# Router matmuls with rows as the stationary operand, and projections turned over four PSUM banks

## The edit

The router's 512 rows become the stationary operand, in four tiles of 128. The high and low router weights lie side by side as 16 moving columns. For each row tile and each of two depth chunks there is one matmul with the high rows against all 16 columns and one with the low rows against the high 8. The result has rows on partitions at once, so ScalarE's copy and the four transposes are gone; VectorE adds the two halves with a copy and an addition. In the first stage the q/k, index and value units go round four banks, the two of `hp` and the two of `tp`, and the waits are changed to match.

```diff
-        rp = bank("rp", [P, GR])
-        rt = bank("rt", [P, RT, E])
-        vo = rp[:].rearrange("p (c n) -> p c n", c=DC)
+        rt = bank("rt", [P, RT, 2 * E])
+        vo = bank("vo", [P, DC, D])
+        units = [hp[:, 0, :], hp[:, 1, :], tp[:, 0, :], tp[:, 1, :]]
+        UNIT_I, UNIT_IK, UNIT_V = NQK, NQK + DC, NQK + DC + 1
+        def unit(n):
+            return units[n % len(units)]
...
+            def router():
+                for r in range(RT):
+                    rs_ = slice(r * P, (r + 1) * P)
+                    for c in range(DC):
+                        pe.matmul(rt[:, r, :], xTh[:, c, rs_], w.wr[:, c, :], start=(c == 0), stop=False)
+                        ins = pe.matmul(rt[:, r, 0:E], xTl[:, c, rs_], w.wr[:, c, 0:E], start=False, stop=(c == DC - 1))
+                ins.then_inc(rt_done, 1)
...
-                for c in range(DC):
-                    ins = three(rp[0:E, :], (w.wrh[:, c, :], w.wrl[:, c, :]), (xTh[:, c, :], xTl[:, c, :]),
-                                c == 0, c == DC - 1)
-                ins.then_inc(router_done, 1)
+                router()
...
-                    if f == 2:
-                        for r in range(RT):
-                            ins = pe.transpose(rt[:, r, :], rs[:, r * P:(r + 1) * P], w.ident[0:E, 0:E])
-                        ins.then_inc(rt_done, 1)
...
             def project_qk(g, n):
-                if n >= 2:
-                    pe.wait_ge(qk_read, g * NQK + n - 1)
+                if n == 2 and (not isinstance(g, int) or g < NG - 2):
+                    pe.wait_ge(xTl_set, (g + 3) * DC)
...
             def project_i(g):
                 for n in range(DC):
-                    pe.wait_ge(qk_read, g * NQK + 2 + n + 1)
-                    turned(n, n * P, P, w.wiqh, w.wiql).then_inc(i_done, 1)
-                pe.wait_ge(i_read, g * NI + 1)
-                turned(DC, 0, ID, w.wikh, w.wikl).then_inc(i_done, 1)
+                    pe.wait_ge(qk_read, g * NQK + n + 1)
+                    turned(UNIT_I + n, n * P, P, w.wiqh, w.wiql).then_inc(i_done, 1)
+                pe.wait_ge(qk_read, g * NQK + 3)
+                turned(UNIT_IK, 0, ID, w.wikh, w.wikl).then_inc(i_done, 1)
...
             def project_v(g):
                 for r in range(RT):
-                    if r < 2:
-                        pe.wait_ge(i_read, g * NI + 2 + r)
+                    if r == 0:
+                        pe.wait_ge(qk_read, g * NQK + 4)
                     else:
-                        pe.wait_ge(v_read, g * RT + r - 1)
+                        pe.wait_ge(i_read, g * NI + r)
...
-                act.wait_ge(router_done, g + 1)
-                act.activation(rs[:], rp[0:E, :], ACT.Copy).then_inc(rs_set, 1)
...
             def router_max(g):
                 dve.wait_ge(rt_done, g + 1)
-                n = step(dve.reduce_max(rm[:], rt[:], AX.X))
+                n = step(dve.tensor_copy(rl[:], rt[:, :, E:2 * E]))
                 dve.wait_ge(dve_step, n)
-                dve.tensor_tensor(rx[:], rt[:], rm[:].unsqueeze(2).to_broadcast([P, RT, E]),
+                n = step(dve.tensor_tensor(rl[:], rt[:, :, 0:E], rl[:], ALU.add))
+                dve.wait_ge(dve_step, n)
+                n = step(dve.reduce_max(rm[:], rl[:], AX.X))
+                dve.wait_ge(dve_step, n)
+                dve.tensor_tensor(rx[:], rl[:], rm[:].unsqueeze(2).to_broadcast([P, RT, E]),
                                   ALU.subtract).then_inc(rx_set, 1)
```

More of the change, by code:

```diff
@@ L90, in macaron_kernel @@
         w.w2l = sb(outer, nc, "w2l", [P, FC, D], FP32R)
-        w.wrh = sb(outer, nc, "wrh", [P, DC, E], FP32R)
-        w.wrl = sb(outer, nc, "wrl", [P, DC, E], FP32R)
+        w.wr = sb(outer, nc, "wr", [P, DC, 2 * E], FP32R)
         w.b1c = sb(outer, nc, "b1c", [P, FC])
@@ L146, in ffn_project_phase @@
         hl = buf("hl", [P, FC, GR], FP32R)
-        rs = buf("rs", [E, GR])
+        rl = buf("rl", [P, RT, E])
         re = buf("re", [P, RT, E])
@@ L223, in ffn_project_phase @@
         xTl_set = count("xTl_set")
-        router_done = count("router_done")
-        rs_set = count("rs_set")
         rt_done = count("rt_done")
@@ L455, in ffn_up @@
                 if later(g):
-                    pe.wait_ge(rs_set, g)
+                    pe.wait_ge(rx_set, g)
                 else:
                     pe.wait_ge(wr_set, 2)
-                if isinstance(g, int) and g == 1:
-                    pe.wait_ge(vo_copied, DC + 1)
-                for c in range(DC):
-                    ins = three(rp[0:E, :], (w.wrh[:, c, :], w.wrl[:, c, :]), (xTh[:, c, :], xTl[:, c, :]),
-                                c == 0, c == DC - 1)
-                ins.then_inc(router_done, 1)
+                router()
                 for f in range(FC):
@@ L469, in ffn_up @@
                         pe.wait_ge(v_read, (g - 1) * RT)
-                    if f == 2:
-                        pe.wait_ge(rs_set, g + 1)
-                        if later(g):
-                            pe.wait_ge(rx_set, g)
                     if not later(g) and f % (FC // 2) == 0:
@@ L501, in turned @@
                 for c in range(DC):
-                    ins = three(hp[0:m, n % 2, :], (wh[:, c, lo:lo + m], wl[:, c, lo:lo + m]),
+                    ins = three(unit(n)[0:m, :], (wh[:, c, lo:lo + m], wl[:, c, lo:lo + m]),
                                 (yTh[:, c, :], yTl[:, c, :]), c == 0, c == DC - 1)
@@ L512, in project_i @@
                 for n in range(DC):
-                    pe.wait_ge(qk_read, g * NQK + 2 + n + 1)
-                    turned(n, n * P, P, w.wiqh, w.wiql).then_inc(i_done, 1)
-                pe.wait_ge(i_read, g * NI + 1)
-                turned(DC, 0, ID, w.wikh, w.wikl).then_inc(i_done, 1)
+                    pe.wait_ge(qk_read, g * NQK + n + 1)
+                    turned(UNIT_I + n, n * P, P, w.wiqh, w.wiql).then_inc(i_done, 1)
+                pe.wait_ge(qk_read, g * NQK + 3)
+                turned(UNIT_IK, 0, ID, w.wikh, w.wikl).then_inc(i_done, 1)
             def project_v(g):
                 for r in range(RT):
-                    if r < 2:
-                        pe.wait_ge(i_read, g * NI + 2 + r)
+                    if r == 0:
+                        pe.wait_ge(qk_read, g * NQK + 4)
                     else:
-                        pe.wait_ge(v_read, g * RT + r - 1)
+                        pe.wait_ge(i_read, g * NI + r)
                     rs_ = slice(r * P, (r + 1) * P)
                     for c in range(DC):
-                        ins = three(hp[:, (r + 1) % 2, 0:D + IH], (yTh[:, c, rs_], yTl[:, c, rs_]),
+                        ins = three(unit(UNIT_V + r)[:, 0:D + IH], (yTh[:, c, rs_], yTl[:, c, rs_]),
                                     (w.wvwh[:, c, :], w.wvwl[:, c, :]), c == 0, c == DC - 1)
@@ L532, in output_values @@
                 pe.wait_ge(vo_loaded, 48)
-                pe.wait_ge(rs_set, 1)
                 for n in range(DC):
@@ L616, in index_queries @@
                     act.wait_ge(i_stored, g * (4 * DC + 2) * 16)
-                act.activation(iqh[:, c, :], hp[:, c, :], ACT.Identity, bias=w.biqc[:, c:c + 1]).then_inc(iqh_set, 1)
-                act.activation(iqf[:, c, :], hp[:, c, :], ACT.Identity, bias=w.biqc[:, c:c + 1]).then_inc(i_read, 1)
+                act.activation(iqh[:, c, :], unit(UNIT_I + c), ACT.Identity, bias=w.biqc[:, c:c + 1]).then_inc(iqh_set, 1)
+                act.activation(iqf[:, c, :], unit(UNIT_I + c), ACT.Identity, bias=w.biqc[:, c:c + 1]).then_inc(i_read, 1)
             def index_keys(g):
@@ L623, in index_keys @@
                     act.wait_ge(ikl_set, g)
-                act.activation(ikh[:], hp[0:ID, 0, :], ACT.Identity, bias=w.bikc[:]).then_inc(ikh_set, 1)
-                act.activation(ikf[:], hp[0:ID, 0, :], ACT.Identity, bias=w.bikc[:]).then_inc(i_read, 1)
+                act.activation(ikh[:], unit(UNIT_IK)[0:ID, :], ACT.Identity, bias=w.bikc[:]).then_inc(ikh_set, 1)
+                act.activation(ikf[:], unit(UNIT_IK)[0:ID, :], ACT.Identity, bias=w.bikc[:]).then_inc(i_read, 1)
             def projected_high(g):
@@ L880, in products @@
                     dve.wait_ge(rot_set, 2 * g + n // 2)
-                bank = hp[:, n % 2, :]
+                bank = unit(n)
                 for t, k in ((rc, 0), (rsn, 1)):
@@ L899, in values @@
                     dve.wait_ge(v_done, g * RT + r + 1)
-                    dve.tensor_tensor(vf[:, r, :], hp[:, (r + 1) % 2, 0:D + IH], w.bvw[:], ALU.add).then_inc(v_read, 1)
+                    dve.tensor_tensor(vf[:, r, :], unit(UNIT_V + r)[:, 0:D + IH], w.bvw[:], ALU.add).then_inc(v_read, 1)
             def index_keys_low(g):
@@ L954, in router_split @@
                 dve.wait_ge(wr_loaded, 16)
-                dve.tensor_copy(w.wrh[:], wrf).then_inc(wr_set, 1)
+                dve.tensor_copy(w.wr[:, :, 0:E], wrf).then_inc(wr_set, 1)
                 dve.wait_ge(wr_set, 1)
-                dve.tensor_tensor(w.wrl[:], wrf, f32(w.wrh[:]), ALU.subtract).then_inc(wr_set, 1)
```

(1 more changed line is left out.)

## The computation

```python
def ffn(x, Wr, W1, b1, W2, b2):           # x: 8192 rows x 256
    probs = softmax(x @ Wr.T)             # 8 experts, only the last one is evaluated
    h = gelu(x @ W1[7] + b1[7])           # 1024 wide
    return (h @ W2[7] + b2[7]) * probs[:, 7:8]

x = x + 0.5 * ffn(layernorm(x), ...)
x = x + attention(layernorm(x), ...)      # q, k (rotary), v, index queries, index keys, index weights; top 64 keys
x = x + 0.5 * ffn(layernorm(x), ...)
```

## Baseline

| what | value |
|---|---|
| time, median of 3 runs | 2521.64 us (2520.17 to 2522.27) |
| the profiled execution's own time | 2519.64 us |
| its span | 2517.8 us |
| busy: PE, PEld, DVE, ACT, POOL | 96%, 81%, 80%, 68%, 56% |
| PE, DVE, ACT busy in 250:300 us (first stage) | 47.83, 38.85, 27.53 of 50 us |
| PE, DVE, ACT busy in 2200:2300 us (last stage) | 100.00, 65.16, 38.78 of 100 us |
| granted TensorE clock in both stretches | 1.00 |

### Its profile

How to read it: one execution, slowest core, us unless ns; L and a number is a source line. 1 busy time by engine, 2 the same in 40 slices (tenths; PEclk the granted TensorE clock), 3 DMA queues, 4 the chain that set the end, 5 groups by cost and what they waited for, 6 DMA issues and landing times. The chain is left out here.

```text
span 2517.8 us, 51887 instructions
## 1 busy us (share of the span) xinstructions
PE 2410.5 (96%) x14316; PEld 2044.0 (81%) x14316; DVE 2013.0 (80%) x8829; ACT 1722.1 (68%) x2267; POOL 1400.2 (56%) x914
## 2 busy tenths in 40 slices
PE   7999999999859999999999999999999987999999
PEld 6888888787638888888888888888888866888888
DVE  6777777777648999999999999999999974666675
ACT  5454545454458899989999999999999953434342
POOL 3224242333468888888888888888888840000000
PEclk9999999999979999999999999999999998999999
DMA  4356574747771111341112511125211101121121
GB/s 127 82 161 166 146 183 130 193 125 199 188 222 50 51 50 50 100 150 50 50 50 67 183 50 50 50 58 162 80 50 50 50 21 57 59 67 58 59 65 42
DMA packets 222991, 239.52 MB, mean 95 GB/s; under 512 B 34784, under 2 KB 167904, under 8 KB 222944
## 3 DMA queue, kind: packets, MB, share of 16 engines
q1 hardware_dynamic: 222944, 238.96, 33.5%
HBM read 142.30 MB, written 96.60 MB: 95 GB/s over the span
## 5 line engine op out<-in xcount | busy, mean ns | idle before, releaser
L1660 ACT ACTIVATE relus<-zp 128x1024 f32<-128x1024 f32 x512 | 513.1, 1017 | 28.4 <-PE zp L1547 24.1
L1817 DVE MAX8 cand<-sc 128x8 f32<-128x32 f32 x4096 | 401.6, 184 | 0.1
L1777 POOL TENSOR_TENSOR u<-u,relus 128x1024 f32<-128x1024 f32 x127 | 306.0, 2409 | 18.2
L1772 POOL TENSOR_TENSOR u<-u,relus 128x1024 f32<-128x1024 f32 x127 | 305.5, 2405 | 18.2
L1769 POOL TENSOR_TENSOR u<-u,tie 128x1024 f32<-128x1024 f32 x127 | 306.0, 2409 | 10.6
L1547 PE MATMUL zp<-ik,iq 128*128 128x512 f32 x1024 | 280.5, 406 | 29.1 <-POOL tie L1753 21.8
L1667 ACT ACTIVATE relus<-relus,iw 128x1024 f32<-128x1024 f32 x256 | 295.3, 1154 | 12.2
L1531 PE MATMUL op<-v,pTh 128*128 128x256 f32 x1024 | 295.4, 288 | 0.1
L1533 PE MATMUL op<-v,pTh 128*128 128x256 f32 x1024 | 287.3, 281 | 0.0
L1532 PE MATMUL op<-v,pTl 128*128 128x256 f32 x1024 | 287.2, 280 | 0.0
L1547 PE MATMUL zp<-ik,iq_odd 128*128 128x512 f32 x1024 | 278.7, 404 | 3.2 <-ACT relus L1660 3.2
(11 more groups left out here) (214 smaller groups left out, 6679.8 us busy)
## 6 DMA issues: line engine op xcount, KB each, us to landing
iq<-iq_scratch SPq DMA_DIRECT2D x64, 256.0 KB, 3.8
qT<-qT_scratch SPq DMA_DIRECT2D x64, 256.0 KB, 2.6
kT<-kT_scratch SPq DMA_DIRECT2D x64, 256.0 KB, 4.6
iq_odd<-iq_scratch SPq DMA_DIRECT2D x64, 256.0 KB, 3.7
v<-v_scratch SPq DMA_DIRECT2D x32, 512.0 KB, 6.0
xaa<-in_x SPq DMA_DIRECT2D x16, 512.0 KB, 3.4
xra<-in_x SPq DMA_DIRECT2D x16, 512.0 KB, 6.3
csa<-in_cs_t SPq DMA_DIRECT2D x16, 512.0 KB, 6.2
```

The costliest lines, as they stand in the source:

```text
L1660: act.activation(relus[:, head, keys], zp[:, n % 2, :], ACT.Relu).then_inc(relu_set, 1)
L1772: pool.tensor_tensor(u[:, keys], u[:, keys], relus[:, 2, keys], ALU.add).then_inc(pool_step, 1)
L1777: pool.tensor_tensor(u[:, keys], u[:, keys], relus[:, 1, keys], ALU.add).then_inc(u_set, 1)
L1817: n = step(dve.max(ranks[:, g, :], quads[:, g // (BLOCK // GRP), g % (BLOCK // GRP), :, :]))
```

## Forecast, written ahead of the run

The prediction took TensorE to bound both feed-forward stages, with the attention between untouched. From 2521.6 us it took 20 us for the banks and 6 us for the router, about 2496 us; it predicted 2497 us, range 2486 to 2511 us.

## Timing with the edit

Faster: a run takes 0.76% less time than it did.

The kernel takes 2501.69 us (2500.11 to 2503.18, 4 runs) where the one before takes 2520.9 us beside it: a ratio of 0.9924, with a 95% interval of 0.9906 to 0.9941, or 19.2 us less. The profiled execution's span is 2501.4 us.

What follows compares the result with a forecast made beforehand.

Steps and rivals of the forecast that it cites:

- What bounds it: Both feed-forward stages: TensorE sets the pace, busy 100 of 100 us in the last and 47.8 of 50 in the first.
- The banks: First stage: four banks close TensorE's waits of 14.6 and 9.3 us, 23.9 us together, counted as 20 us gained.
- VectorE closing in on the first stage: First stage: VectorE would free banks barely in time and start late on the hidden units, so 4 us were taken off.
- The router's matmuls: Router: sixteen matmuls at 0.085 us, 1.6 us with getting in and out, against 1.82 us; 6 us gained over 32 groups.
- VectorE has a little room for two more operations: Router: VectorE's two extra operations on 32 columns fall into a stretch where it has a little room; no cost counted.
- The sum: Whole kernel: 2521.6 us less 20 and 6 us, about 2496 us, predicted as 2497 us.
- The opposite outcome: Router: full loads do not overlap, 0.19 us each, 38 us over 32 groups; kernel about 2544 us; slower given 0.06.

## Review

### Why the time was forecast right and both of its terms wrong

**The main cause of the outcome.** The gain comes from the banks alone, and the router takes half of it back. With only the four banks added to the kernel before, it takes 2485.6 us, 35.6 us less; with only the new router, 2538.1 us, 17.0 us more; with both, 2501.7 us, 19.2 us less.

**What bounds it: right in the first stage, wrong in the last.** TensorE was taken as the pace setter in both feed-forward stages, so that any time taken from its row comes off the end. In the first stage that held: the steps from start to start in its row, waits for banks included, account for a group's 41.21 us before and 38.67 us after. In the last stage it failed for half of each group. There the way from the first hidden matmul to the first output matmul leads through VectorE, in the kernel before as well: its last two pairs of transposes start 0.06 us behind the end of the normalised rows that they read. The share of busy time, 100 of 100 us, does not show this: a transpose is listed with 0.27 to 0.33 us where two of a dense row start 0.11 us apart, so the listed time of one covers a short wait of the next.

**The banks: right in mechanism, the size wrong.** The forecast took the 23.9 us listed as idle and struck 4 us off for VectorE: 20 us. The banks alone brought 35.6 us. The term was mis-sized because the listed idle time starts only at a matmul's modelled end, which lies some 0.16 us behind the start of its successor in a dense row, and because the step behind a wait is longer too. One wait listed as 0.88 us cost 1.14 us from start to start, one listed as 0.63 us cost 0.90 us (0.79 and 0.11), and one that is listed as nothing cost 0.19 us. Together these are 2.23 of the 2.37 us that a group lost when only the banks were added.

**VectorE closing in on the first stage: wrong.** VectorE was expected to release the banks late once TensorE ran 1.6 us per group ahead (the listed waits are 0.88 and 0.63 us in a group, 1.5 us), for a loss of 4 us. That loss never appeared. The kernel after shows no wait of TensorE between 150 and 600 us, and its index, key and value units follow each other at the dense step.

**The router's matmuls: wrong in size.** Each was priced at 0.085 us, from four small transposes, and the sixteen with getting in and out at 1.6 us. They take 0.11 us each and 1.70 us for sixteen, and the first hidden matmul behind them steps 0.32 us instead of 0.23: 1.79 us against the 1.82 us that the old matmuls and transposes took. On TensorE's own row the new router is hardly cheaper. It exchanges six matmuls of 512 moving columns for sixteen that each load 128 columns. Those with 16 moving columns and those with 8 step alike, which points to the loads as what sets the spacing; no run changed the loads alone. The Trainium skill, TensorE: Matmul & The Clock Gate, section LDWEIGHTS (loading the stationary operand), gives a load's time in ns as its columns over 1.2, an estimate of 107 ns for 128 columns; the 0.11 us between starts here agree. The four small transposes do not: they too load 128 columns each, but from 8 partitions and not 128, and take 0.34 us together, 0.085 us each, which is less than that estimate. For them the measurement decides, and it shows that they were a poor model for full loads.

**VectorE has a little room for two more operations: wrong, and it turned the sign.** This is the step that failed worst: it did no harm in the first stage and did in the last. There VectorE works without a break from the second hidden unit to the next rows' normalisation, and TensorE takes that result at its transposes. The trace of the kernel before shows this row without a break already (2238.09 to 2246.68). Here is the stretch from the first hidden matmul to the first output matmul, in one steady group of each kernel, in us. VectorE's first cast makes the high part of the first hidden unit:

| | first hidden matmul to VectorE's first cast | from there to its first normalisation | from there to the first output matmul | sum |
|---|---|---|---|---|
| before | 2.48 | 8.42 | 1.63 | 12.53 |
| after | 2.57 | 8.88 | 1.63 | 13.08 |
| after, the four operations moved behind the normalisation | 2.57 | 8.10 | 1.64 | 12.31 |

The 0.43 us that the four small transposes had cost TensorE lay inside this stretch, which VectorE bounded, so taking them out gained nothing. The copy and the addition put 0.44 us on VectorE ahead of the normalisation, and they came out at the end in full; another 0.09 us came from the later start of the first cast. That is 0.55 us; the other 0.31 us of the group's 0.86 us are the router's longer row ahead of it (1.70 against 1.39 us). In the kernel after, TensorE starts its transposes 0.65 us behind the dense step. Over the stage this makes 12.1 us in the fourteen steps from the second router to the last, some 7.7 us through VectorE and 4.4 us in TensorE's row; the first group, which starts at the lower clock in both kernels (0.54 before, 0.50 after), is 2.6 us longer. With the four router operations moved behind the normalisation, and nothing changed on TensorE, the group fell from 26.36 to 25.60 us, the last stage from 432.5 to 420.7 us and the kernel to 2491.2 us. The Trainium skill, TensorE: Matmul & The Clock Gate, section "Architectural detail: the array is 16× 32×32, not 1× 128×128", says that VectorE's queue is strictly first in, first out; by that rule the normalisation cannot pass the router's operations, and the run that moved them in the program agrees.

**The sum.** The forecast was 20 us from the banks and 6 us from the router, 2497 us with its rounding; measured are 35.6 us gained and 16 to 17 us lost. The errors, 16 us one way and 22 to 23 us the other, nearly cancel, so the forecast total within 5 us of the measured one says little for its terms. The opposite outcome was priced with loads of 0.19 us each that do not overlap; traces show 0.11 us, and the 0.19 us listed for each load overlaps its neighbours. The slowdown of the router alone came by another way, which the forecast had in hand and dismissed.

**What stays open.** In the first stage the new router saves 0.14 us per group in the steady part, 2.0 us over thirteen steps, and 0.9 us behind the last router; yet with the router alone the attention starts 2.0 us later than before. The loss lies in the first two groups: from the first router to the second it takes 37.50 us instead of 35.26, from there to the third 44.39 us instead of 41.73. In the second group the granted clock is lower than before, as told below. In the first group it is listed as 1.00 in both kernels, and yet the sixteen router matmuls take 3.43 us there and the old six 2.53 us. What lengthens the first groups was not isolated.

### What to carry to other kernels

Price a wait from start to start against the dense step of the same instructions, not by the idle time listed for it: here the listed 1.5 us per group were 2.4 us. Before moving small operations to an engine with idle time, find the stretch where it works without a break and see who takes its result at the end. Here 0.44 us on VectorE came out in full in each group of a stage in which VectorE looked a third idle and TensorE looked fully busy. Compare the end of what an instruction reads with its start, even where no wait is listed. Turning operands round to save moving columns paid next to nothing here (1.79 against 1.82 us), as each short matmul brought a full weight load: count those at their spacing.

### What the runs showed of the hardware

At a granted clock of 1.00, matmuls of 8 and 16 moving columns, each with a fresh load of 128 columns over 128 partitions, start 0.11 us apart; those of 256 columns, with the same loads, start 0.12 us apart. From 256 moving columns down to 8, the spacing falls by 0.01 us only. The small transposes, with 8 moving columns and 128 loaded columns over 8 partitions, take 0.085 us each.

The granted TensorE clock differs early in the first stage. The windows view of 50 to 60 us, columns as in its header (PE, PEld, DVE, ACT, POOL busy, then clock, DMA share, GB/s), first of the kernel before and then of the kernel after:

```profile
50.00:60.00 10.00, 10.00 (x41) 7.76 (x39) 6.17 (x10) 8.34 (x15) 4.66 (x4) 0.86 0.01 2
```

```profile
50.00:60.00 10.00, 10.00 (x36) 8.58 (x35) 2.49 (x5) 6.02 (x12) 6.32 (x6) 0.54 0.12 42
```

A mean of 0.86 is 2.4 GHz for most of the window and 0.54 is 1.2 GHz for nearly all of it. In both kernels TensorE had waited twice, 0.77 or 0.78 us and 2.3 us, at the second norm's transposes just before. At that lower level the sixteen router matmuls of the second group take 3.41 us instead of 1.79 us. The other kernels with the new router in the first stage had 0.50 to 0.55 in this window, and the banks alone, with the old router, 0.78. So the lower clock goes with the new router in these six traces. There is one profile of each kernel, and no run isolated why.
